# Experts stage: the one-hot pieces of VectorE one step earlier, the turn of the routing rows in step 3, the marks in step 6

## What was changed

VectorE makes each one-hot piece one step earlier: `low_hot(m, 1)` moves from step 0 of its period to step 7 of the period before, and so on through the pieces; `low_hot(m, 3)`, which stood in step 4, stands in step 3. ScalarE's `turned` for them moves to steps 1, 3, 5 and 7, TensorE's `turn` from step 4 to step 3, and VectorE's `marks` from step 7 to step 6; `sums` now stands ahead of `indices`. GpSimd's waits are rewritten so that `low` still follows the one-hot piece of its own step.

```diff
--- before.py
+++ after.py
@@ -1406,11 +1406,11 @@
             def low(m, i, j, left):
 
                 pool.wait_ge(s_gp, m * AG + j + 1)
-                if left > 1 or j < 5:
+                if left > 1 or j < 4:
                     if j % 2:
-                        pool.wait_ge(s_uh, NQ * m + (j + 1) // 2 + 2)
+                        pool.wait_ge(s_oc, NQ * m + j // 2 + 3)
                     else:
-                        pool.wait_ge(s_oc, NQ * m + j // 2 + 2)
+                        pool.wait_ge(s_uh, NQ * m + j // 2 + 3)
                 ts = slice(j * 16, (j + 1) * 16)
                 nc.gpsimd.tensor_tensor(gp[i][:, 1, :, ts], gh[i][:, j], gp[i][:, 0, :, ts], ALU.subtract).then_inc(s_gl, 1)
 
@@ -1483,17 +1483,18 @@
             softmax_exp(1)
             turned(0, 0)
             turned(0, 1)
+            turned(0, 2)
             pad(1)
             softmax_exp(2)
 
             def period(m, it, i, first, left):
                 for j in range(AG):
                     high(m, i, j)
-                    if j in (0, 2):
-                        turned(m, 2 + j // 2)
+                    if j == 1:
+                        turned(m, 3)
                     if left > 1:
-                        if j in (4, 6):
-                            turned(m + 1, j // 2 - 2)
+                        if j in (3, 5, 7):
+                            turned(m + 1, j // 2 - 1)
                         gelu(m + 1, 1 - i, j)
                     if left > 3 and j == 5:
                         softmax_exp(m + 3)
@@ -1584,7 +1585,7 @@
                     combine(m - 2, i, AG - 1)
                 for j in range(AG):
                     weights(m, j)
-                    if left > 1 and j == 4:
+                    if left > 1 and j == 3:
                         turn(m + 1)
                     if left > 4:
                         sims(m + 4, *later(it, i, 4), SIM_AT[j], SIM_AT[j + 1])
@@ -1707,6 +1708,7 @@
             high_hot(0, 0)
             low_hot(0, 0)
             high_hot(0, 1)
+            low_hot(0, 1)
 
             def period(m, it, i, first, left):
                 gate(m, i, 0)
@@ -1714,41 +1716,41 @@
                     finish(m - 2, *later(it, i, -2))
                 if left > 3:
                     largest(m + 3)
-                low_hot(m, 1)
+                high_hot(m, 2)
                 gate(m, i, 1)
                 if left > 3:
+                    sums(m + 3)
                     indices(m + 3, 0, 8)
-                    sums(m + 3)
-                high_hot(m, 2)
+                low_hot(m, 2)
                 gate(m, i, 2)
                 if left > 2:
                     experts_of(m + 2)
                 if left > 3:
                     indices(m + 3, 8, 11)
-                low_hot(m, 2)
+                high_hot(m, 3)
                 gate(m, i, 3)
                 if left > 3:
                     indices(m + 3, 11, QG)
-                high_hot(m, 3)
+                low_hot(m, 3)
                 gate(m, i, 4)
                 if left > 3:
                     best(m + 3)
-                low_hot(m, 3)
+                if left > 1:
+                    high_hot(m + 1, 0)
                 gate(m, i, 5)
                 if left > 3:
                     places(m + 3)
                 if left > 1:
-                    high_hot(m + 1, 0)
+                    low_hot(m + 1, 0)
                 gate(m, i, 6)
                 if left > 3:
                     normal(m + 3)
-                if left > 1:
-                    low_hot(m + 1, 0)
-                gate(m, i, 7)
-                if left > 3:
                     marks(m + 3)
                 if left > 1:
                     high_hot(m + 1, 1)
+                gate(m, i, 7)
+                if left > 1:
+                    low_hot(m + 1, 1)
 
             passes(dve, period)
             finish(SUBTILES - 2, SUBTILES // 2 - 1, 0)
```

## The computation

```
sx, ix = top_k(sim[0], 8); sy, iy = top_k(sim[1], 8)       # 64 keys per side and head
all_scores = sx[..., :, None] + sy[..., None, :]
all_indices = ix[..., :, None] * 64 + iy[..., None, :]
scores, pk = top_k(all_scores, 8)
indices = take_along_axis(all_indices, pk)                 # expert = 128 values high, 32 values low
h = gelu_new(einsum('bnd,bnhkd->bnhk', x, down_embed[indices]))
h = softmax(scores) * h
out = einsum('bnhk,bnhkd->bnd', h, up_embed[indices])
```

## Baseline

| | before |
|---|---|
| time, median of 3 runs | 3624.07 us (3623.07 to 3626.49) |
| profiled execution | 3624.16 us, span 3622.3 us |
| granted TensorE clock, mean | 0.926 |
| VectorE busy | 3238.4 us, 89% |
| TensorE busy | 3062.3 us, 85% |
| GpSimd busy | 2035.4 us, 56% |
| ScalarE busy | 1533.8 us, 42% |

### Its profile

How to read it: one execution, slowest core, us unless ns; L and a number is a source line. 1 busy time by engine, 2 the same in 40 slices (tenths; PEclk the granted TensorE clock), 3 DMA queues, 4 the chain that set the end, 5 groups by cost and what they waited for, 6 DMA issues and landing times.

```text
span 3622.3 us, 88015 instructions
## 1 busy us (share of the span) xinstructions
PE 3062.3 (85%) x31299; PEld 2222.9 (61%) x31299; DVE 3238.4 (89%) x8845; ACT 1533.8 (42%) x2229; POOL 2035.4 (56%) x2416
## 2 busy tenths in 40 slices
PE   5888888888888755789889889989988988988988
PEld 2333333333333344577778777777777777777777
DVE  5999999999999946999999999999999999999997
ACT  3233332333333122445545545545545544545544
POOL 3666666666666501555565565655665565565564
PEclk9999998999998966899999999999999999999999
DMA  3111111111111020000000000000000000000000
GB/s 106 30 44 38 32 32 43 35 43 38 32 33 41 29 89 11 10 18 17 12 17 17 14 14 17 14 14 17 16 13 17 15 13 17 17 12 17 17 11 15
DMA packets 87815, 94.30 MB, mean 26 GB/s; under 512 B 13376, under 2 KB 80864, under 8 KB 87104
## 3 DMA queue, kind: packets, MB, share of 16 engines
q1 hardware_dynamic: 87744, 93.39, 8.4%
HBM read 55.60 MB, written 25.17 MB: 22 GB/s over the span
## 4 chain that ended last, share of the span: by engine, by line
PE 31%; DVE 22%; issue 5%; DVEq 2%; POOL 0%; ACT 0%; POOLq 0%
PE ps_s L1521 4%; PE ps_a L1558 4%; DVE i L1619 4%; PE ps_o L1568 4%; PE ps_o L1569 4%; PE ps_o L1570 4%; PE ps_h L1544 3%; PE ps_h L1543 3%; DVE s L1608 3%; PE ps_h L1542 3%; DVE vl L1680 3%; DVE uh L1674 3%; DVE ecode L1656 2%; DVE vl L1677 2%; DVE stage L1687 2%
## 5 line engine op out<-in xcount | busy, mean ns | idle before, releaser
L1415 POOL TENSOR_TENSOR gp<-stage,gp 128x512 f16<-128x512 f32 x512 | 592.1, 1161 | 789.7 <-DVE vl L1680 410.2
L337 POOL TENSOR_TENSOR prod<-state,q_s 128x512 f32<-128x512 f32 x512 | 659.7, 1290 | 446.2 <-DVE state L632 443.1
L1544 PE MATMUL ps_h<-ext,down_t 128*128 128x128 f16 x4096 | 765.1, 228 | 0.0
L1543 PE MATMUL ps_h<-ext,down_t 128*128 128x128 f16 x4096 | 764.2, 228 | 0.0
L1542 PE MATMUL ps_h<-ext,down_t 128*128 128x128 f16 x4096 | 762.7, 227 | 0.4 <-ACT stage L1468 0.3
L1477 ACT ACTIVATE gp<-stage 128x512 f16<-128x512 f32 x512 | 322.5, 630 | 1008.8 <-DVE stage L1687 1007.6
L632 DVE TENSOR_TENSOR_SCAN state<-fb,carry,kv 128x512 f32<-128x512 f32 x512 | 650.6, 1273 | 19.6 <-POOL prod L337 19.6
L796 PE MATMUL o_ps<-prod,red 128*128 128x512 f32 x1024 | 570.4, 640 | 98.1 <-DVE og L569 95.5
L1568 PE MATMUL ps_o<-up_s,gp 128*128 128x256 f16 x2048 | 573.7, 280 | 3.7 <-POOL gp L1415 2.2
L1569 PE MATMUL ps_o<-up_s,gp 128*128 128x256 f16 x2048 | 571.5, 279 | 0.0
L1570 PE MATMUL ps_o<-up_s,gp 128*128 128x256 f16 x2048 | 569.3, 278 | 0.0
(11 more groups left out here) (225 smaller groups left out, 5484.2 us busy)
## 6 DMA issues: line engine op xcount, KB each, us to landing
v_s<-v_p SPq DMA_DIRECT2D x192, 64.0 KB, 2.0
x_in<-in_L_attn_x SPq DMA_DIRECT2D x16, 512.0 KB, 3.9
x_res<-in_L_attn_x SPq DMA_DIRECT2D x16, 512.0 KB, 3.8
x2t_dram<-x2t SPq DMA_DIRECT2D x16, 512.0 KB, 3.0
x_dram<-x SPq DMA_DIRECT2D x16, 512.0 KB, 4.0
exs<-x2t_dram SPq DMA_DIRECT2D x64, 128.0 KB, 2.1
ext<-x2t_dram SPq DMA_DIRECT2D x64, 128.0 KB, 2.0
ex<-x_dram SPq DMA_DIRECT2D x64, 128.0 KB, 2.0
```

Source lines behind the costliest of these rows:

```text
L337: nc.gpsimd.tensor_tensor(prod[:, u % NPROD, :], state[:, u % NS, :], q_s[b][:, u // D, :], ALU.mult).then_inc(s_prod, 1)
L1415: nc.gpsimd.tensor_tensor(gp[i][:, 1, :, ts], gh[i][:, j], gp[i][:, 0, :, ts], ALU.subtract).then_inc(s_gl, 1)
L1543: nc.tensor.matmul(out_k, down_t[:, 0, c, l, :], xt[i][:, 1, c, :], start=False, stop=False)
L1544: last = nc.tensor.matmul(out_k, down_t[:, 1, c, l, :], xt[i][:, 0, c, :], start=False, stop=c == EG - 1)
```

## Timing with the edit

The kernel needs nearly the same time, 0.23% more.

| | before | changed |
|---|---|---|
| time, median of 15 runs each, side by side | 3624.07 us (3618.67 to 3627.06) | 3632.54 us (3628.28 to 3636.34) |
| profiled execution: time, span | 3624.16, 3622.3 us | 3634.1, 3632.2 us |
| VectorE busy | 3238.4 us | 3347.4 us |
| TensorE busy | 3062.3 us | 3049.1 us |
| granted TensorE clock, mean | 0.926 | 0.941 |

The changed kernel takes 1.0023 of the time before, 95% interval 1.0015 to 1.0031: slower by 0.2%, where 2.3% faster was forecast. The expected gain came almost in full, 100 of 103 us of idle, and was spent again on the same engine.

A forecast was written before the change was run, and what follows sets the result against it. VectorE was taken as the bound in the experts stage, taking turns waiting with TensorE. From 3624 us, less 103 of VectorE idle, plus 18 for a new wait, came 3539 us, between 3510 and 3585.

The forecast's parts named there:

- What bounds the kernel: Experts stage: VectorE is the bound, but it and TensorE take turns waiting; TensorE loses 36.2 us in 360 us.
- The gain of 103 us: Last gate of a period and first of the next: VectorE's idle for late weight matmuls goes, 1.6 us in 64 periods.
- A new wait of 18 us at the first gate: Next period's first gate: waits for ScalarE's last GELU, 2.3 us against 2.0, so 0.3 us a period.
- The price of the step: Step 7: holds only the low one-hot, three operations of about 0.68 us, together 2.0 us.
- As many overlaps as before: GpSimd's pieces against high one-hots: 1.73 us instead of 1.22 in an overlap, with the number of overlaps unchanged.
- The strongest slower case named in the forecast: All four high one-hots fall on GpSimd's work, 98 us; first-gate wait 38 us; 3657 us. Chance of slower 0.07.

## Review

### Why the prediction was wrong

**Main cause.** The change removed VectorE's waits for TensorE and filled the room with VectorE operations held behind GpSimd. Idle ahead of the gate fell by 100 us (103.4 to 3.3), and VectorE's busy time for the same operations rose by 109 us (3238.4 to 3347.4); 100 against 109 is about the 8.5 us by which the kernel became slower. The largest part is `sums`, which the change puts ahead of the first eight `indices`: its second operation starts 0.05 us after GpSimd's lookup (the multiplication of the marks with the experts' numbers, 1.41 us) and lasts 1355 ns on average instead of 179. With `sums` put back behind the `indices` the kernel takes 3544.65 us, 88 us less than the changed kernel; with VectorE's order kept and only GpSimd's lookup made to wait for `sums` it takes 3557.71 us, 75 us less, and the operation is back at 179 ns.

**What bounds the kernel: right, but with a link missing.** It was said that VectorE and TensorE take turns waiting, TensorE for the low one-hot and VectorE for TensorE's weight matmuls. In the changed kernel the chain of waits holds TensorE with 1% of the span instead of 31%. The forecast let the late low one-hot alone make VectorE idle. In the kernel before, TensorE waited 3.5 us in every period, but VectorE idled (1.8 us) only in the 53 of 58 periods in which TensorE's clock also fell to 1.2 GHz for a stretch, and not at all in the five that kept 2.4 GHz.

**The gain of 103 us: right.** 100 us of the idle went. It is also a gain in time, not only in the profile: the moved one-hots, turn and marks without the swap of `sums` make 3544.65 us, 80 us less than before, where 3539 had been forecast for the whole change. That the two are so near is in part luck: a new wait of 18 us that the forecast added did not show, and 16.3 us of longer VectorE operations (3238.4 to 3254.7), which it had not counted, stood in its place.

**A new wait of 18 us at the first gate, for ScalarE's last GELU: it did not show, and a hold covered it.** The idle ahead of all gates is 3.3 us. The price of the step had been taken without collisions; in the trace the low one-hot in this step begins with an operation of 1.21 us instead of 0.67, held behind `low`, and the GELU is done at 2124.17 us, before the low one-hot ends at 2124.51. Without that hold the low one-hot would have ended 0.54 us earlier, 0.20 us before the GELU (an estimate from these times), so a wait near the forecast 0.3 us a period is not disproved. With `marks` moved back into this step that operation took 698 ns on average, and the gates still idled 3.3 us, but there `marks` fills the step as well; no run has this step without either.

**"As many overlaps as before": the step that failed.** The forecast expected GpSimd's operations to meet the high one-hots as often as before, so the price of all meetings was put at nothing. They were counted for the high one-hots alone, from one record of 1.73 us. That group did improve, by 31.5 us (344.8 to 313.3). Every other operation of VectorE that had moved against GpSimd was taken at its old price: `sums` against the lookup and the `low` ahead of it (89 us more), the low one-hot's first multiply in step 5 against the `low` that stands behind GpSimd's `decode`, its work on the found indices (54 us), and its compare in step 7 against the `low` that starts just behind the gate there, since nothing stands between that gate and the one-hot any more (31 us). The shorter subtraction in `best` and cast in `marks` give back 24 us. The swap of `sums` was in the diff and had no term at all. The strongest slower case named in the forecast was a collision too, but of the high one-hots, which did not come.

**A rival that fell.** A period, one subtile's eight steps, is about 34 us long before and after, which looks as if another loop held it there. With `sums` put back behind the `indices` a period is 32.53 us in one stretch, the kernel takes 3544.65 us, and the gates idle 3.3 us, not the 70 us or more that such a loop would bring back.

**The page's rule.** The Trainium skill, page "SBUF — State Buffer", section "Who interferes with whom", says that a VectorE instruction with two SBUF inputs contends with a GpSimd instruction that reads SBUF, and that whichever issues second blocks until the first is done. The traces agree for every stretched two-input operation shown here: the second operation of `sums` ends 0.06 us after the lookup that it met, and the low one-hot's compare and first multiply 0.55 and 0.54 us after the `low` that they met. The same section says that an instruction with at most one SBUF input, outside some modes, does not contend; the gate, which reads PSUM beside one SBUF tensor, kept 742 to 744 ns in the two kernels and their four variants, and the `indices`, which read PSUM beside one, take 220 ns on average in the kernel before, where they run beside the lookup, and 220 in the changed one, where they follow it.

**What stays open.** The two collisions of the low one-hot were not taken away without making others: with `sums` put back, `marks` back in the last step and GpSimd's `decode` one `low` later, the kernel took 3528.52 us, with 81 us less in the compare and the multiply than with `sums` put back alone (3544.65 us), and 57 us more in two other operations. With `sums` ahead of the `indices` in the kernel before, the kernel took 3745.56 us, 120.5 us more; 93 are VectorE's longer operations, and 27 are idle, which the trace shows in the periods with a granted clock of 0.91. No run held TensorE's clock at one level, so its part is read from periods of one trace, and why the clock stayed up in five periods with the same waits is open.

### What to carry to other kernels

When operations of VectorE change places, price each of them anew against what GpSimd runs at that moment: a small one of 0.18 us took 1.36 us here, 75 us more over the run. Put operations that read PSUM, like the index searches and the gate, where GpSimd is busy, and those with two SBUF inputs where it waits. Compare busy time per operation and not only idle time: a hold is part of the busy record, so an engine can look fuller and be slower. When TensorE waits, look at its granted clock behind the wait too: what follows can cost more than the wait.

### What the runs showed of the hardware

The hold goes both ways. In step 4 of the changed kernel a high one-hot starts 0.11 us before a small GpSimd operation. The one-hot takes its usual 1.22 us; the GpSimd operation takes 1.34 us and ends 0.23 us after it. The order is the same in 61 periods, and the mean is 1.34 us. With `decode` moved behind the next `low`, the GpSimd operation takes 376 ns on average:

```profile
2111.07 1.22 DVE L1675 TENSOR_TENSOR uh<-iota,rtt 128x2048 f16<-128x2048 f16 x1
```

```profile
2111.18 1.34 POOL L1374 TENSOR_SCALAR ix<-i 128x64 f32<-128x64 uint32 x1
```

A cast of 128x64 from uint32 to f16, with its one input in SBUF, is held too: 195 ns on average in the changed kernel and 523 with `marks` back in the last step, where it starts during GpSimd's `low`. The Trainium skill, page "SBUF — State Buffer", section "Who interferes with whom", counts casts among the operations that can enter a mode which takes the shared ports; no run here shows the mode.

In the four kernels whose gates no longer wait, time is VectorE's busy time plus nearly a constant. The span less VectorE's busy time is 284.8 us in the changed kernel, 287.9 with `sums` put back, 282.3 with GpSimd's lookup behind `sums` and 288.7 with `marks` and `decode` moved too, though their times differ by up to 104 us. In the kernel before it is 383.9 us, and 412.9 with `sums` first.
